# Gate and up products by Strassen's seven block products, in a fused attention and MLP kernel

**Profile.** The page is one execution under the profiler, slowest core; times in us unless marked ns, Lnnn a source line. Parts: engine busy times, 40 slices in busy tenths (PEclk is TensorE's granted clock), DMA queues, the critical chain, the costliest instruction groups (busy, mean ns, idle before and its releaser), DMA issues.

```text
span 2211.3 us, 34031 instructions; the slowest of 8 cores (2187.8 to 2211.3 us)
## 1 busy us (share of the span) xinstructions
PE 2142.7 (97%) x13572; PEld 1267.3 (57%) x13680; DVE 791.9 (36%) x1049; ACT 662.8 (30%) x947; POOL 79.4 (4%) x105
## 2 busy tenths in 40 slices
PE   3999999999999999999999999999999999999997
PEld 2676766777555664565565466456556545645653
DVE  3455655555763213222321312222231232122222
ACT  4455555555343330231132033023103302311310
POOL 1000000000322000000000000000000000000000
PEclk9999999999999999999999999999999999999999
DMA  8595233321332520110011011011001101100103
GB/s 218 110 238 109 56 59 59 58 39 55 133 131 110 199 72 1 44 57 15 29 44 43 3 56 58 1 43 44 29 15 58 43 1 53 49 15 29 58 23 151
DMA packets 21314, 144.03 MB, mean 65 GB/s; under 512 B 2848, under 2 KB 2976, under 8 KB 11424
## 3 DMA queue, kind: packets, MB, share of 16 engines
q1 hardware_dynamic: 14976, 96.48, 12.3%
q0 software_dynamic: 5456, 45.09, 9.9%
q10 hardware_dynamic: 720, 0.19, 0.0%
HBM read 156.43 MB, written 27.26 MB: 83 GB/s over the span
## 4 chain that ended last, share of the span: by engine, by line
PE 95%; DMA 2%; issue 1%; DVE 1%; ACT 1%; POOL 0%; ACTq 0%; DVEq 0%; POOLq 0%; SPq 0%
PE HALF L761 44%; PE HALF L813 22%; PE PJ L678 9%; PE PJ L661 4%; PE PJ L643 3%; PE SC L643 3%; PE SC L678 3%; PE TP L599 2%; PE OP L710 2%; PE SC L696 2%; PE SC L661 1%; PE HALF L750 1%; DMA W_f<-f_blob 1%; DMA XT_f<-x_full 1%; DMA BQKV<-f_blob 1%
## 5 line engine op out<-in xcount | busy, mean ns | idle before, releaser
L761 PE MATMUL HALF<-YF_f,UD_f 128*128 128x384 bf16 x3024 | 501.7, 326 | 0.0
L761 PE MATMUL HALF<-YF_f,GD_f 128*128 128x384 bf16 x3024 | 501.7, 326 | 0.0
L813 PE MATMUL HALF<-DDG_f,HBUF_f 128*128 128x512 bf16 x2256 | 494.8, 379 | 2.5
L761 PEld LDWEIGHTS HALF<-YF_f,GD_f 128*128 128x128 bf16 x3024 | 295.9, 98 | 196.2
L761 PEld LDWEIGHTS HALF<-YF_f,UD_f 128*128 128x128 bf16 x3024 | 295.9, 98 | 195.5
L813 PEld LDWEIGHTS HALF<-DDG_f,HBUF_f 128*128 128x128 bf16 x2304 | 225.4, 98 | 271.0
L946 DVE SCALAR_TENSOR_TENSOR HBUF_f<-HALF,USC,SIG_f 128x1152 bf16<-128x1152 f32 x64 | 90.7, 1417 | 761.8 <-PE HALF L761 748.7
L1056 ACT ACTIVATE SIG_f<-HALF,GSC 128x1152 f32<-128x1152 f32 x64 | 78.1, 1220 | 805.1 <-PE HALF L761 805.1
L957 DVE TENSOR_TENSOR YS_f<-YS_f,HALF 128x2048 f32<-128x2048 f32 (+1 forms) x73 | 164.8, 2258 | 338.2 <-PE HALF L813 338.2
L1052 ACT ACTIVATE UD_f<-GUD_f 128x2048 bf16<-128x2048 uint8 x63 | 120.4, 1911 | 298.4 <-PE HALF L761 297.5
L678 PE MATMUL PJ<-XHF_f,W_f 128*128 128x384 bf16 x1136 | 200.9, 326 | 5.5 <-DVE QH_f L877 3.1
(11 more groups left out here) (59 smaller groups left out, 1070.2 us busy)
## 6 DMA issues: line engine op xcount, KB each, us to landing
GUD_f<-u_blob SPq DMA_DIRECT2D x64, 768.0 KB, 4.4
W_f<-f_blob POOLq DMA_DIRECT2D x24, 1024.0 KB, 8.6
XT_f<-x_full SPq DMA_DIRECT2D x9, 1024.0 KB, 10.9
YT_f<-x_full SPq DMA_DIRECT2D x9, 1024.0 KB, 5.1
y_res<-YT_f SPq DMA_DIRECT2D x9, 1024.0 KB, 3.9
YS_f<-y_res SPq DMA_DIRECT2D x9, 1024.0 KB, 8.2
wo_bf<-f_blob POOLq DMA_DIRECT2D x1, 8192.0 KB, 49.9
WO_f<-wo_bf SPq DMA_DIRECT2D x4, 2048.0 KB, 14.5
```

Source lines behind the costliest of these rows:

```text
L761: mm = e.matmul(half[:, piece * 512:piece * 512 + R.qn], weights_of[:, c * 128:(c + 1) * 128], B.YF[:, c * R.tq + piece * R.qn: c * R.tq + ...
L813: mm = e.matmul(half[:, d:d + 512], B.HBUF[:, c2 * R.tq + j * 128: c2 * R.tq + (j + 1) * 128], B.DDG[:, c2 * 2048 + d:c2 * 2048 + d + 512] ...
```

**Starting point.**

| | us |
|---|---|
| time, median of 3 (range) | 2212.54 (2211.02 to 2213.77) |
| the profiled execution's own time | 2212.89 |
| its span on the slowest core (a FIRST core) | 2211.3 |
| spans of the FIRST cores | 2209.9 to 2211.3 |
| spans of the LAST cores | 2187.8 to 2191.5 |
| busy on the slowest core: TensorE | 2142.7 (97%) |
| VectorE | 791.9 (36%) |
| ScalarE | 662.8 (30%) |
| GpSimd | 79.4 (4%) |

**Computes.**

```python
# x: (4, 2048, 2048) float32
x = x + attn(layernorm(x), Wqkv, bqkv, Wo, bo)     # 16 heads of 128
# feed-forward: weights are integers 0..255 in (I, H), (I, H), (H, I); H = 2048, I = 8192
Wg = (gate_w - 128.0) * gate_scale[:, None]
Wu = (up_w - 128.0) * up_scale[:, None]
Wd = (down_w - 128.0) * down_scale[:, None]
y = layernorm(x)
h = silu(y @ Wg.T) * (y @ Wu.T)
x = x + h @ Wd.T
```

**Modification.** Gate and up weights are now taken in units: unit n is gate (n even) or up (n odd) for two chunks of I. A unit's weights are a 2 x 2 block matrix A (two rows of 128, two halves of H of 8 chunks), and the tokens a 2 x 2 block matrix B (two halves of H, two blocks of sn = 512 columns on FIRST or 448 on LAST). The four output blocks are made from seven products of 8 matmuls instead of eight:

| product, in order | bank |
|---|---|
| A22 x (B21 - B11) | b |
| (A11 + A12) x B22 | c |
| (A11 + A22) x (B11 + B22) | a |
| (A21 - A11) x (B11 + B12) | d |
| (A12 - A22) x (B21 + B22) | a, added |
| (A21 + A22) x B11 | b, added |
| A11 x (B12 - B22) | c, added |

The token sums are made once per kernel by VectorE (B21 and B12 are overwritten by their differences; Z1, Z6, Z7 hold the others). The weight sums are made for every unit, three on VectorE and two on GpSimd. ScalarE copies banks b and a to float32 buffers between the products, GpSimd adds one to the other, and VectorE makes the five other additions of a unit. On FIRST the last token tile (128 columns) does not fit the two blocks and is multiplied plainly: 32 matmuls of 128 columns per unit. Down products run in groups of 4 chunks on FIRST and 8 on LAST, each behind the first unit of the next group. Down weights come in a transfer of their own, issued by GpSimd. The core of the diff (bank_of gives a bank of the unit's half of PSUM, the halves alternate over the list of users):

```diff
+    def make_users(self):
+        order = []
+        for n in range(NU):
+            order.append(("u", n))
+            if n and n % self.igr == 0:
+                order += [("d", n // self.igr - 1, j) for j in range(self.nq)]
+        return order + [("d", self.ngr - 1, j) for j in range(self.nq)]
+    def down_chunks(self, n):
+        return {0: (), 1: (), 2: (0, 1)}.get(n, (n - 1,))
...
-            e.dma_start(out=B.GUD8[ic % 2][:, :], in_=u8_src(ic)
-                        ).then_inc(d_u[ic % 2], 16)
-            for j in range(2 * ic - 4, 2 * ic - 2):
+        for n in range(1, NU):
+            for j in range(3 * n - 3, 3 * n):
                 if j < R.nq:
                     e.dma_start(out=B.YS[j][:, :],
                                 in_=y_res[j * 128:(j + 1) * 128, :]
                                 ).then_inc(d_ys, 16)
+            if n + 1 < NU:
+                e.wait_ge(cen_ok, 4 * (n + 1))
+                gate_up(n + 1)
 
...
+        for n in range(NU):
+            t0, t1 = t_bufs(B, n)
+            e.wait_ge(sc_ok, 2 * n + 2)
+            e.wait_ge(c_ok, 5 * n + 1)
+            e.tensor_tensor(t0[:, :], t0[:, :], t1[:, :], ALU.add
+                            ).then_inc(t_ok, 1)
+            for ic in R.down_chunks(n):
+                if ic + 1 < ICH:
+                    e.wait_ge(dd_ok, ic + 1)
+                    e.dma_start(out=B.RDN[:, :], in_=dn_src(ic + 1)
+                                ).then_inc(d_dn, 16)
+            if n + 1 < NU:
+                differences(e, R, n + 1)
         for j in range(R.nq):
-            for i, cols in enumerate(last_halves(R, IGR - 1, j)):
-                e.wait_ge(dn_ev, R.nq * (IGR - 1) + j + 1 + i)
+            for i, cols in enumerate(last_halves(R, R.ngr - 1, j)):
+                e.wait_ge(dn_ev, R.nq * (R.ngr - 1) + j + 1 + i)
                 e.dma_start(out=out_hbm[j * 128:(j + 1) * 128, cols],
                             in_=B.YS[j][:, cols]).then_inc(d_out, 16)
         e.wait_ge(d_out, 16 * (R.nq + 1))
+    def differences(e, R, n):
+        B = BUFS[R]
+        e.wait_ge(cen_ok, 4 * n + 4)
+        if n:
+            e.wait_ge(m_mm, 7 * n - 3)
+        e.tensor_tensor(B.S6[:, :], B.A21[:, :], B.A11[n % 2][:, :],
+                        ALU.subtract).then_inc(sp_ok, 1)
+        if n:
+            e.wait_ge(m_mm, 7 * n - 2)
+        e.tensor_tensor(B.S7[:, :], B.A12[:, :], B.A22[:, :],
+                        ALU.subtract).then_inc(sp_ok, 1)
 
     def tensor_engine(e, R):
         B = BUFS[R]
...
+        def operand(i, j):
+            return [B.YF[:, (8 * i + c) * R.tq + j * R.sn:
+                         (8 * i + c) * R.tq + (j + 1) * R.sn]
+                    for c in range(8)]
+        def summed(z):
+            return [z[:, c * R.sn:(c + 1) * R.sn] for c in range(8)]
+        B11, B12, B21, B22 = (operand(i, j) for i in range(2)
...
+        def product(n, bank, w, x, more=False):
+            for c in range(8):
+                mm = e.matmul(bank_of(R, n, bank),
+                              w[:, c * 128:(c + 1) * 128], x[c],
+                              start=(c == 0 and not more), stop=(c == 7),
+                              skip_group_check=more)
+            mm.then_inc(m_mm, 1)
...
+        def block_unit(n):
+            q, up = n // 2, n % 2
+            done = h_ok if up else sg_ok
+            e.wait_ge(cen_ok, 4 * n + 4)
+            if R.plain and n:
+                plain(n)
+            if n == 0:
+                e.wait_ge(z4_ok, len(R.z_tiles()))
+            product(n, "b", B.A22, B21)
+            e.wait_ge(sv_ok, 3 * n + 2)
+            product(n, "c", B.S5, B22)
+            if n == 0:
+                e.wait_ge(z1_ok, len(R.z_parts()))
+            product(n, "a", B.S1, summed(B.Z1))
+            e.wait_ge(sp_ok, 2 * n + 1)
+            if R.plain and n:
+                e.wait_ge(done, R.per_pair * q + 1)
+            if n == 0:
+                e.wait_ge(z6_ok, len(R.z_tiles()))
+                e.wait_ge(pj_ev, len(R.unit))
+            product(n, "d", B.S6, summed(B.Z6))
+            e.wait_ge(sp_ok, 2 * n + 2)
+            e.wait_ge(sc_ok, 2 * n + 2)
+            if n == 0:
+                e.wait_ge(z7_ok, len(R.z_tiles()))
+            product(n, "a", B.S7, summed(B.Z7), more=True)
+            e.wait_ge(sv_ok, 3 * n + 3)
+            product(n, "b", B.S2, B11, more=True)
+            e.wait_ge(c_ok, 5 * n + 1)
+            if n == 0:
+                e.wait_ge(z3_ok, len(R.z_tiles()))
+            product(n, "c", B.A11[n % 2], B12, more=True)
...
         e.wait_ge(ex, R.ni)
         e.wait_ge(os_ok, R.ni)
-        e.wait_ge(gd_ok, 1)
-        for piece in range(R.pieces - 1):
-            gate_piece(0, B.GD, gate_set(0), piece)
-        e.wait_ge(ud_ok, 1)
-        gate_piece(0, B.UD, gate_set(1), 0)
-        for i in range(4):
-            y_group(R.nq - 1, i)
-        e.wait_ge(tp_cp, R.group["y", R.nq - 1, 3])
-        gate_piece(0, B.GD, gate_set(0), R.pieces - 1).then_inc(g_mm, 1)
-        for piece in range(1, R.pieces):
-            mm = gate_piece(0, B.UD, gate_set(1), piece)
-        mm.then_inc(u_mm, 1)
...
+        for user in R.users:
+            half_free(user)
+            if user[0] == "d":
+                down_tile(*user[1:])
+            else:
+                block_unit(user[1])
+            if user == ("u", 0):
+                if R.plain:
+                    for i in range(4):
+                        y_group(R.nq - 1, i)
+                    e.wait_ge(tp_cp, R.group["y", R.nq - 1, 3])
+                    e.wait_ge(c_ok, 2)
+                    plain(0)
+                e.wait_ge(tp_cp, R.group["y", R.nq - 1, 3])
 
     def vector_engine(e, R):
...
+        def token_sums(j):
+            lo, hi = R.z_cols(j)
+            if lo >= hi:
+                return
+            n = R.z_tiles().index(j) + 1
+            e.wait_ge(tp_cp, R.group["y", j, 3])
+            e.tensor_tensor(z_block(B.Z7, lo, hi), token_block(1, 0, lo, hi),
+                            token_block(1, 1, lo, hi), ALU.add
+                            ).then_inc(z7_ok, 1)
+            e.wait_ge(z7_ok, n)
+            e.tensor_tensor(token_block(1, 0, lo, hi),
+                            token_block(1, 0, lo, hi),
+                            token_block(0, 0, lo, hi), ALU.subtract
+                            ).then_inc(z4_ok, 1)
+            e.tensor_tensor(z_block(B.Z6, lo, hi), token_block(0, 0, lo, hi),
+                            token_block(0, 1, lo, hi), ALU.add
+                            ).then_inc(z6_ok, 1)
+            e.wait_ge(z6_ok, n)
+            e.tensor_tensor(token_block(0, 1, lo, hi),
+                            token_block(0, 1, lo, hi),
+                            token_block(1, 1, lo, hi), ALU.subtract
+                            ).then_inc(z3_ok, 1)
+        def last_sum(lo, hi):
+            e.wait_ge(pj_mm, R.unit["o", R.nq - 1, 3, 0])
+            e.tensor_tensor(z_block(B.Z1, lo, hi), token_block(0, 0, lo, hi),
+                            token_block(1, 1, lo, hi), ALU.add
+                            ).then_inc(z1_ok, 1)
+        def sums_1_5(n):
+            A11 = B.A11[n % 2]
+            e.wait_ge(cen_ok, 4 * n + 4)
+            if n:
+                e.wait_ge(m_mm, 7 * n - 4)
+            e.tensor_tensor(B.S1[:, :], A11[:, :], B.A22[:, :], ALU.add
+                            ).then_inc(sv_ok, 1)
+            e.tensor_tensor(B.S5[:, :], A11[:, :], B.A12[:, :], ALU.add
+                            ).then_inc(sv_ok, 1)
+        def sum_2(n):
+            if n:
+                e.wait_ge(m_mm, 7 * n - 1)
+            e.tensor_tensor(B.S2[:, :], B.A21[:, :], B.A22[:, :], ALU.add
+                            ).then_inc(sv_ok, 1)
         e.wait_ge(d_mask, 16)
+        summed = None
         for s in R.slots:
...
+        sums_1_5(0)
+        sum_2(0)
+        last_sum(*R.z_parts()[0])
         y_norm(R.nq - 1)
+        if not R.plain:
+            token_sums(R.nq - 1)
+            last_sum(*R.z_parts()[1])
 
...
+        def product_of(n, out, c, row, sig):
+            e.scalar_tensor_tensor(out, c, USC[:, n - 1 + row:n + row], sig,
+                                   op0=ALU.mult, op1=ALU.mult
+                                   ).then_inc(h_ok, 1)
+        def hidden(n, row, lo, width):
+            cc = (n - 1) % R.igr + row
+            return B.HBUF[:, cc * R.tq + lo:cc * R.tq + lo + width]
+        def combine(n):
+            q, up, sn = n // 2, n % 2, R.sn
+            t0, t1 = t_bufs(B, n)
+            m = 7 * n
+            if up and n % R.igr == 1 and n > 1:
+                e.wait_ge(dn_mm, R.nq * (n // R.igr))
+            if up and R.plain:
+                e.wait_ge(p_mm, n + 1)
+                e.wait_ge(sg_ok, R.per_pair * q + R.per_pair)
+                for row in range(2):
+                    hp = e.scalar_tensor_tensor(
+                        hidden(n, row, 2 * sn, 128),
+                        plain_bank(R, n)[:, 128 * row:128 * row + 128],
```

(220 more changed lines are left out.)

193 lines of the change are left out of this document (89 added, 104 removed).

**Forecast.** TensorE was taken to bound the feed-forward stage; LAST 2191 - 99 + 10 + 8 = 2110 us, FIRST 2211 - 125 + 10 = 2096, LAST setting the time. Predicted 2112 us, range 2093 to 2155.

**After the run.** The kernel now needs 5.4% more time.

The kernel became slower: 2332.57 us (median of 4 runs, 2330.66 to 2335.47) against 2212.14 us before, a ratio of 1.0545 (95% interval 1.0527 to 1.0563). All cores lost, the LAST ones most: 2317.8 to 2332.0 us against 2187.8 to 2191.5; the FIRST ones 2257.1 to 2261.9 against 2209.9 to 2211.3. In some executions, of the kernel before too, cores 0 to 3 or 4 to 7 show a lower granted clock and take some per cent longer, and the times given here leave such executions out (one of 2421.45 us with GpSimd's differences cut, and 2215.82 and 2481.48 us with everything on VectorE).

The account below looks back on a forecast made before the run.

Parts of the forecast that it names:

- Gate and up on LAST save 99 us on TensorE: LAST feed-forward: dropping one product in eight removes 64 units x 8 matmuls of 0.194 us, about 99 us.
- the sum had 2110: Forecast LAST time: 2191 - 99 + 10 + 8 = 2110 us.
- 10 us for the start of the stage: LAST feed-forward start: token sums must precede the first product, idling TensorE some 10 us.
- 8 for waits: LAST: 8 us added to the forecast time for waits inside units.
- FIRST gains 125 us: FIRST gate and up: fewer matmul columns save 30 to 130 us, likeliest 125.
- 0.215 us for a matmul of 512 columns: FIRST gate and up: 64 x 56 such matmuls, scaled from 0.166 to about 0.215 us each, total 771 us.
- The narrow matmuls: FIRST gate and up: 2048 matmuls of 128 columns whose weights barely hide, 120 to 220 us.
- the 10 us allowed: FIRST: 10 us added in 2211 - 125 + 10 = 2096 us; the stage's start should idle TensorE some 10 us.
- VectorE's work per unit on LAST is 9 to 10.5 us and fits beside TensorE's 10.6: LAST units: VectorE's down weights, additions, products and three weight sums take 9 to 10.5 us, close to bounding LAST.
- The way to the other side: Strongest way to a slower kernel: additions between products do not keep up; 2.5 us wait per unit gives about 2260 us.
- Its other figure, 1.7 us of wait per unit: LAST: at over 1.7 us of wait in each of 64 units the saving is gone.
- The chance of 0.05 for slower: Whole kernel: chance 0.05 of slower, against 0.93 faster and 0.02 within 0.2%.

**Why the prediction was wrong.**

**The outcome and its main cause.** The prediction was 2112 us, faster by 4.5%; the kernel took 2332.57, slower by 5.4%. The cause of the gap on the LAST cores, which set the time, is that GpSimd's two weight differences per unit and VectorE's three weight sums cannot run at the same time: both read two operands from SBUF, and whichever comes second is held until the other has ended. VectorE's sums took 342 us on the slowest core instead of about 131 (192 sums at 0.68 us), and TensorE waited 113.6 us for them and 44.9 us for a copy that came late behind them. With only GpSimd's differences cut to 8 columns the LAST cores took 2124 to 2141 us, about 190 us less, with VectorE's instructions unchanged, and three of the four FIRST cores took 2131 to 2132 us instead of 2257 to 2262. With the differences moved to VectorE and nothing left out the kernel took 2179.85 us in one run, 1.5% less than the 2212.52 us of the kernel before on the same chip, although VectorE then has more to do.

**Gate and up on LAST save 99 us on TensorE: right.** Before, 32 matmuls of 448 columns came every 6.05 us, 774 us for 128 such passes; a unit without waits takes 10.59 us, 678 us for 64. With nearly all sums cut the LAST cores ended at 2113 to 2125 us, where the sum had 2110 with its 10 us for the start of the stage and 8 for waits. The start cost somewhat more than was assumed: on the slowest core TensorE stood 11.0 us for the last token tile's norm and 2.4 us for the token sums, and its first two products then took 3.1 us each instead of 1.7.

**FIRST gains 125 us: too much.** Before, 48 matmuls of 384 columns come every 7.80 us, so 6144 are 998 us, not the 1020 us that busy time gave. A unit after is 13.88 us, 888 us for 64. The saving is 110 us. The prediction's 0.215 us for a matmul of 512 columns was right (8 come every 1.73 us), though its 0.166 us scaled by 512/384 gives 0.221: the base was too long, the result was not. The narrow matmuls, feared at 0.06 to 0.11 us, take 0.056. Then 2211 - 110 leaves 2101, and the FIRST cores took 2128 to 2137 us in every run without the blocking differences (but for one core with 2156.5 us at a clock of 0.977). With nearly all sums cut, core 2 shows where these 29 us lie: the first two units took 48.2 us instead of 27.8, where the first chunk before took 2.9 us more than the later ones; TensorE stood 3.1 us before the last down products; and the output ended 17.1 us after its last transfer was issued instead of 8.8. So the 10 us allowed were too few. This error would have made FIRST the slower kind (2130 us) and moved the time by 20 us; alone it would have stayed within the range.

**VectorE's work per unit on LAST is 9 to 10.5 us and fits beside TensorE's 10.6: here the prediction failed.** The durations were each right for an engine alone: 0.68 us for a sum of 16-bit operands, 2.28 for the down weights, 0.62 for an addition from PSUM. The step that failed is adding them up, and comparing the sum with TensorE's time, as if GpSimd's work were free of charge to VectorE; GpSimd's two differences (4.7 us per unit, blocking included) stand nowhere in the sum. The measured sums cost 342 / 64 = 5.3 us per unit where 1.8 to 3.3 was assumed, and VectorE stood another 75.6 us (37.8 + 37.8) for GpSimd's addition of the copied banks, which takes 3.05 us when it meets the scaling of the down weights and 1.13 when it does not. That second wait did not set the time: with GpSimd's differences cut VectorE stood 77.7 us for the same addition, and the LAST cores took 2124 to 2141 us. The trace of before could not show the weight sums' part: on the slowest core GpSimd had no busy time at all from 720 to 2138 us.

**The way to the other side was named, and its cause was not.** That "the additions between products do not keep up, on VectorE or on GpSimd, which now share one serial chain per unit" is what the slowest core shows, with about 2.5 us of wait per unit (158.5 / 64). It was priced at 2260 us, 70 us short. (Its other figure, 1.7 us of wait per unit, brings LAST to the 2212 us of before; LAST's own saving of 99 us is gone at 1.55.) The largest part of the 70 us is the clock. The same 5376 recorded matmuls of the stage kept TensorE busy for 1111 us on the slowest core and for 1069 on the same core with nearly all sums cut: 42 us. After a wait of 3.23 us 8 matmuls took 3.14 us instead of 1.68, at the lower of the clock's two levels, and the granted clock of the LAST cores was 0.971 to 0.981 against 0.987 to 0.989 with the differences on VectorE and 0.989 with nearly all sums cut. In one pair of units of the slowest core (29.9 us against 21.2) waits are 5.45 us and slow matmuls about 2.8 us. The chance of 0.05 for slower was too low for a change that hands a new, serial load to two engines at once.

**What is left of VectorE's load.** With GpSimd rid of all arithmetic in this stage the kernel took 2161 to 2164 us, still 40 us above the LAST cores without most sums; TensorE waited 30 us for ScalarE's copy of a bank, which waits for VectorE's last products of the unit before. So the load is real, but it is worth about 40 us, and GpSimd's part in it about 170 (2332.6 less 2162). The kernel's time could win only about 25 us of it, since the FIRST cores took 2134 to 2137 us in those runs. Whether a better order of VectorE's instructions would win them back was not tried.

**What to carry to other kernels.**

GpSimd is not a free second vector engine: before work is shared with it, list which VectorE instructions near it have two inputs in SBUF, and count each pair that can meet as one after the other. Here five weight sums on VectorE alone (5 x 0.68 us) beat three there and two on GpSimd (5.3 + 4.7 us) by 153 us of kernel time. A wait of TensorE can cost more than its own length: in one pair of units waits of 5.45 us came with about 2.8 us of matmuls at the lower clock.

**What the runs showed of the hardware.**

- Blocking is by whole instructions. An addition of 8 columns (0.15 us alone) took 3.52 us beside two GpSimd instructions of 2.1 us: it was not let in between them. In the next unit such an addition was let in: it took 1.90 us and ended 0.02 us after the first of the two. What decides between the two is not shown. With 1024 columns the sum that waits for both takes 3.97 us on average, the one that waits for one 2.55.
- GpSimd is held in the same way: 448 columns of float32 took 1.13 us alone and 3.05 us when the scaling of 2048 down weights (2.28 us, two SBUF inputs) had started 0.23 us earlier.
- A VectorE addition with one input in PSUM took 0.61 us with or without GpSimd beside it, and weight sums beside GpSimd's memsets (0.948 us) took 0.69 us, as alone.
- A VectorE addition of two 16-bit operands of 1024 columns takes 0.68 us, against 1.22 us for its float32 addition of 1024 columns from PSUM.
